# Layer 2's attention rows through DRAM instead of through TensorE, in a two-layer graph-attention kernel

**Trace summary.** The page is one execution under the profiler, slowest core; times in us unless marked ns, Lnnn a source line. Parts: engine busy times, 40 slices in busy tenths (PEclk is TensorE's granted clock), DMA queues, the critical chain, the costliest instruction groups (busy, mean ns, idle before and its releaser), DMA issues.

```text
span 367.9 us, 10667 instructions
## 1 busy us (share of the span) xinstructions
PE 347.6 (94%) x2801; PEld 330.5 (90%) x2801; DVE 320.6 (87%) x987; ACT 331.1 (90%) x1237; POOL 278.7 (76%) x307
## 2 busy tenths in 40 slices
PE   3868899999999999999999999999999999999984
PEld 3857799999999999999999999999999999997952
DVE  3588899899999989899999989999998988887765
ACT  3449999999999999999999999999999999999652
POOL 5467999997878777787878787787878788787620
PEclk9999999999999999999999999999999999999999
DMA  6677554545354554546354454435344243330112
GB/s 195 215 160 157 138 110 111 113 91 111 104 144 117 148 111 118 133 99 127 108 144 117 141 115 124 130 94 137 103 88 113 88 110 70 103 101 31 43 60 86
DMA packets 55114, 42.37 MB, mean 115 GB/s; under 512 B 20616, under 2 KB 46864, under 8 KB 55056
## 3 DMA queue, kind: packets, MB, share of 16 engines
q1 hardware_dynamic: 55040, 41.70, 44.2%
q10 hardware_dynamic: 16, 0.00, 0.0%
HBM read 31.07 MB, written 8.52 MB: 108 GB/s over the span
## 4 chain that ended last, share of the span: by engine, by line
POOL 45%; issue 28%; PE 14%; ACT 5%; DVE 4%; DMA 2%; POOLq 1%; SPq 0%; DVEq 0%; ACTq 0%
POOL h1T_lo L303 17%; POOL prob L281 13%; POOL zpre L290 8%; POOL rstd L261 4%; ACT e L356 2%; PE p_xl L501 2%; PE p_o L462 2%; PE p_o L477 1%; ACT z L408 1%; PE p_xl L553 1%; DMA maskT<-neg_mask 1%; PE p_xl L449 1%; DVE result L713 1%; PE p_xl L432 1%; PE p_hT L541 1%
## 5 line engine op out<-in xcount | busy, mean ns | idle before, releaser
L281 POOL TENSOR_TENSOR prob<-e,rden 128x512 f32<-128x512 f32 x64 | 66.7, 1042 | 49.9 <-DVE rden L707 48.7
L356 ACT ACTIVATE e<-z,minus_top 128x128 f32<-128x128 f32 x256 | 100.4, 413 | 0.0
L290 POOL TENSOR_TENSOR zpre<-arow,maskT 128x512 f32<-128x512 f32 x64 | 91.6, 1431 | 3.6 <-DMA maskT<-neg_mask 2.8
L303 POOL TENSOR_TENSOR h1T_lo<-h1T,h1T_hi 128x512 fp32r<-128x512 f32 x64 | 82.3, 1286 | 5.9 <-DVE h1T L588 5.9
L408 ACT ACTIVATE z<-zpre,xl 128x128 f32<-128x128 f32 x256 | 83.1, 419 | 0.7 <-POOL zpre L290 0.7
L462 PE MATMUL p_o<-probT,xl 128*128 128x128 f32 x512 | 68.7, 277 | 2.1 <-DVE h1T L588 2.1
L501 PE MATMUL p_xl<-w_hi,h1T_hi 128*128 128x258 f32 x256 | 69.3, 303 | 0.0
L462 PEld LDWEIGHTS p_o<-probT,xl 128*128 128x128 f32 x512 | 62.6, 192 | 3.0 <-issue 1.9
L501 PE MATMUL p_xl<-w_lo,h1T_hi 128*128 128x258 f32 x256 | 63.6, 281 | 0.0
L356 ACT ACTIVATION_READ_ACCUMULATOR e<-z,minus_top 128x1 f32 x256 | 54.7, 214 | 0.0
L501 PEld LDWEIGHTS p_xl<-w_hi,h1T_hi 128*128 128x128 f32 x256 | 48.6, 190 | 0.4 <-issue 0.4
(11 more groups left out here) (89 smaller groups left out, 927.0 us busy)
## 6 DMA issues: line engine op xcount, KB each, us to landing
arow<-a_scr SPq DMA_DIRECT2D x64, 256.0 KB, 3.9
out_dram<-result SPq DMA_DIRECT2D x64, 128.0 KB, 3.1
xs<-in_x_dram SPq DMA_DIRECT2D x15, 512.0 KB, 5.4
adj_raw<-in_adj_dram SPq DMA_DIRECT2D x16, 256.0 KB, 4.4
a_scr<-xl SPq DMA_DIRECT2D x64, 2.0 KB, 2.1
arow<-in_L_gnn_W_dram SPq DMA_DIRECT2D x2, 256.0 KB, 3.3
w<-in_L_gnn_W_dram SPq DMA_DIRECT2D x1, 512.0 KB, 7.2
xs<-in_x_dram SPq DMA_DIRECT2D x1, 384.0 KB, 5.6
```

Of the source, the lines that this page charges most:

```text
L281: pool.tensor_tensor(slots(prob[:, q]), slots(e[:, q]), rden[:, q].unsqueeze(2).to_broadcast([128, 4, 128]), ALU.mult)\
L290: pool.tensor_tensor(slots(zpre[:, q]), arow[:, b % 4].rearrange("p (s a) -> p a s", a=4), maskT[:, g % MS, c].unsqueeze(1).to_broadcast([ ...
L303: pool.tensor_tensor(h1T_lo[:, q], h1T[:, q], h1T_hi[:, q].bitcast(fp32), ALU.subtract)\
L356: last = act.activation(e[:, q, its], z[:, q, its], ACT.Exp, bias=minus_top[:, q, a:a + 1], accum_out=den[:, q, a:a + 1])
```

**Timings so far.**

| | before |
|---|---|
| time, median of 3 | 371.5 us |
| the profiled execution: its time | 369.68 us |
| its span in the trace | 367.9 us |
| TensorE products busy | 347.6 us (94%), 2801 instructions |
| TensorE weight loads busy | 330.5 us (90%) |
| VectorE busy | 320.6 us (87%) |
| ScalarE busy | 331.1 us (90%) |
| GpSimd busy | 278.7 us (76%) |
| DMA queue q1 | 55040 packets, 41.70 MB, 44.2% of 16 engines |

**Computes.**

```python
def gat_layer(x, mask, W, a_src, a_dst, bias, concat):
    B, N, _ = x.shape
    H, F = a_src.shape
    xl = (x @ W).reshape(B, N, H, F)
    asrc = jnp.einsum('bnhf,hf->bnh', xl, a_src)
    adst = jnp.einsum('bnhf,hf->bnh', xl, a_dst)
    e = jax.nn.leaky_relu(asrc[:, :, None, :] + adst[:, None, :, :], 0.2)
    e = jnp.where(mask[..., None], e, -1e9)
    attn = jax.nn.softmax(e, axis=1)
    out = jnp.einsum('bsdh,bshf->bdhf', attn, xl)
    out = out.reshape(B, N, H * F) if concat else out.mean(axis=2)
    return out + bias

mask = (adj > 0) | jnp.eye(N, dtype=bool)[None]
h = jnp.maximum(_layernorm(x, axis=-1), 0.0)
h = jax.nn.elu(gat_layer(h, mask, W1, att_src1, att_dst1, b1, concat=True))
h = gat_layer(h, mask, W2, att_src2, att_dst2, b2, concat=False)
return x + h
```

**Change tried.** Layer 2's source column of a group goes the way that layer 1's goes: GpSimd gathers the four columns (`cols2`, 16 bytes a node), SyncE writes them to DRAM (`a2_scr`) and reads them back broadcast (`arow2`), GpSimd adds the mask for each graph (`zpre2`), and ScalarE's leaky ReLU reads that from SBUF instead of PSUM. The last group's four rows come from TensorE: VectorE scales the identity by the column, and a product with ones sums it over the partitions, beside a product that brings the mask. Graph 0's layer 1 row is made so too, and its mask is added by VectorE. The sums of W2 times the attention vectors move from VectorE's reduction to ScalarE's accumulation, 8 instructions. `ones` holds 1 instead of e, with the factor moved into the bias. All stages get new offsets and a new order within a step, on all engines; the result now waits for the transpose two graphs on, and that transpose no longer waits for the result before.

```diff
         def _(pool):
...
-                if t % G == 0 and group((t - 24) // G):
-                    g = (t - 24) // G
-                    wait(pool, "xl2_ready", G * (g + 1))
-                    wait(pool, "rows2_done", g - 1)
-                    split(xl2[:, g % 3, :, DO], cols2_res[:, :], [cols2_part[:, g % 2, NP * p:NP * p + 4] for p in range(3)],
-                          3 * g, "cols2_step", "cols2_ready")
+                if t % G == 0 and group((t + 4) // G) and (t + 4) // G < NG - 1:
+                    g = (t + 4) // G
+                    wait(pool, "xl2_ready", G * (g + 1))
+                    wait(pool, f"col2_out{g % 2}", 16 * (g // 2))
+                    pool.tensor_copy(cols2[:, g % 2], xl2[:, g % 3, :, DO]).then_inc(S["cols2_ready"], 1)
+                b = t + 2
+                if graph(b) and b < NB - G:
+                    wait(pool, f"row2_in{g % 2}", 16 * (g // 2 + 1))
+                    wait(pool, f"maskT_in{g % 2}", 16 * (g // 2 + 1))
+                    wait(pool, "z2_ready", b - 1)
+                    pool.tensor_tensor(zpre2[:, q], arow2[:, g % 2].rearrange("p (s a) -> p a s", a=G)[:, c], maskT[:, g % MS, c], ALU.add)\
+                        .then_inc(S["zpre2_ready"], 1)
...
         def _(sp):
+                if t % G == 2 and group((t + 2) // G) and (t + 2) // G < NG - 1:
+                    g = (t + 2) // G
+                    wait(sp, "cols2_ready", g + 1)
+                    sp.dma_start(a2_scr[g], cols2[:, g % 2]).then_inc(S[f"col2_out{g % 2}"], 16)
...
+                if t % G == 3 and group((t + 1) // G) and (t + 1) // G < NG - 1:
+                    g = (t + 1) // G
+                    wait(sp, f"col2_out{g % 2}", 16 * (g // 2 + 1))
+                    wait(sp, "zpre2_ready", G * (g - 1))
+                    sp.dma_start(arow2[:, g % 2], a2_scr[g].rearrange("s a -> (s a)").partition_broadcast(128))\
+                      .then_inc(S[f"row2_in{g % 2}"], 16)
...
         def _(act):
+            def w2_column(side):
+                act.wait_ge(S["w2_prod"], side + 1)
+                for h in range(H):
+                    last = act.activation(w2_prod[side][:, h], w2_prod[side][:, h], ACT.Copy,
+                                          accum_out=w2[:, h, DO + side:DO + side + 1])
+                last.then_inc(S["w2_att"], 1)
...
-                    act.activation(z2[:, q], p_o2[:, q, 0:128], ACT.Prelu, bias=xl2[:, g % 3, c, DO + 1:DO + 2], alpha=SLOPE)\
-                       .then_inc(S["z2_ready"], 1)
+                    act.activation(z2[:, q], zpre2[:, q] if b < NB - G else p_xl[:, q, 0:128], ACT.Prelu,
+                                   bias=xl2[:, g % 3, c, DO + 1:DO + 2], alpha=SLOPE).then_inc(S["z2_ready"], 1)
...
-                    act.activation(rows2[:, g % 2], p_rows2, ACT.Copy).then_inc(S["rows2_ready"], 1)
...
         def _(pe):
-                    nc.tensor.transpose(p_rows2, cols2_part[:, g % 2], ident_bf[:, :]).then_inc(S["rows2_done"], 1)
...
-                    nc.tensor.matmul(p_o2[:, q, 0:128], ident_bf[:, :], maskT[:, g % MS, c, :], start=True, stop=False)
-                    nc.tensor.matmul(p_o2[:, q, 0:128], pick[:, c, :], rows2[:, g % 2], start=False, stop=True)\
-                      .then_inc(S["score2_done"], 1)
...
+                if t == -18:
+                    pe.wait_ge(S["diag0_ready"], 1)
+                    pe.wait_ge(S["const_ready"], 2)
+                    nc.tensor.matmul(p_turn[:, :], ones[:, :], zpre[:, 1], start=True, stop=True).then_inc(S["row0_done"], 1)
...
+                if t == 56:
+                    pe.wait_ge(S["diag2_ready3"], 1)
+                    wait(pe, "z2_ready", 62)
+                    nc.tensor.matmul(p_xl[:, 1, 0:128], ident_bf[:, :], maskT[:, (NG - 1) % MS, G - 1, :], start=True, stop=False)
+                    nc.tensor.matmul(p_xl[:, 1, 0:128], ones[:, :], hn[:, 1, 0:128], start=False, stop=True)\
+                      .then_inc(S["score2_done3"], 1)
...
-                    wait(pe, "result_ready", b - 1)
-                    if b == 0:
-                        wait(pe, "z2_ready", 1)
-                    if b == 1:
-                        wait(pe, "z2_ready", 2)
+                    wait(pe, "e2T_ready", b - 1)
                     nc.tensor.transpose(p_o2[:, q, 0:128], e2[:, q], ident[:, :]).then_inc(S["turn2_done"], 1)
...
         def _(dve):
+                if t == -18:
+                    dve.wait_ge(S["row0_done"], 1)
+                    dve.wait_ge(S["maskT_in0"], 16)
+                    dve.tensor_tensor(slots(zpre[:, 0]), slots(p_turn[:, :]),
+                                      maskT[:, 0, 0].unsqueeze(1).to_broadcast([128, 4, 128]), ALU.add).then_inc(S["sum0_ready"], 1)
...
+                    wait(dve, "turn2_done", min(b + 3, NB))
```

More of the change, by code:

```diff
@@ L89, in preln_gat_residual_kernel @@
         xl2 = sb("xl2", [128, 3, G, YW])
[L90 to L92 removed]
+        cols2 = sb("cols2", [128, 2, G])
+        arow2 = sb("arow2", [128, 2, G * N])
+        zpre2 = sb("zpre2", [128, 2, N])
         z2 = sb("z2", [128, 2, N])
@@ L159, in body @@
             def body(t):
[L160 to L172, removed]
+                b = t - 6
+                if graph(b):
+                    wait(sp, "result_ready", b + 1)
+                    sp.dma_start(out[b], result[:, b % 4]).then_inc(S[f"stored{b % 4}"], 16)
+                b = t + 12
+                if graph(b) and b > 0:
+                    wait(sp, f"acol_out{b % 4}", 16 * ((b + 3) // 4))
+                    wait(sp, "zpre_ready", b - 4)
+                    sp.dma_start(arow[:, b % 4], a_scr[b].rearrange("s a -> (s a)").partition_broadcast(128))\
+                      .then_inc(S[f"arow_in{b % 4}"], 16)
+                if t % G == 2 and group((t + 14) // G):
+                    g = (t + 14) // G
                     if g >= 1:
@@ L175, in body @@
                         load_adj(g)
-                b = t - 20
-                if graph(b):
+                if t % G == 0 and group((t + 20) // G):
+                    g = (t + 20) // G
+                    if g >= 2:
+                        load_x(g)
+                if t % G == 3 and group((t + 1) // G) and (t + 1) // G < NG - 1:
[4 more added lines that the diff above has]
+                      .then_inc(S[f"row2_in{g % 2}"], 16)
+                b = t + 14
+                if graph(b) and b > 0:
                     wait(sp, "xl0_ready", b + 1)
                     sp.dma_start(a_scr[b], xl[:, b % XS, 0, FEAT:XW]).then_inc(S[f"acol_out{b % 4}"], 16)
[L180 to L189, removed]
+                if t % G == 0 and group((t + 12) // G):
+                    g = (t + 12) // G
+                    wait(sp, "mask_ready", g + 1)
+                    wait(sp, "zpre2_ready", G * (g - MS + 1))
+                    wait(sp, "zpre_ready", G * (g - MS + 1) - 1)
+                    sp.dma_start(maskT[:, g % MS], neg_mask[:, g % 2].rearrange("p c n -> p (c n)"), transpose=True)\
+                      .then_inc(S[f"maskT_in{g % 2}"], 16)
+                if t % G == 2 and group((t + 2) // G) and (t + 2) // G < NG - 1:
+                    g = (t + 2) // G
+                    wait(sp, "cols2_ready", g + 1)
+                    sp.dma_start(a2_scr[g], cols2[:, g % 2]).then_inc(S[f"col2_out{g % 2}"], 16)
             for c in range(KC):
@@ L262, in layernorm_scale @@
                     .then_inc(S["rstd_ready"], 1)
[L264 to L271, removed]
-            def body(t):
-                b = t - 18
-                if graph(b):
-                    q = b % 2
-                    if b == 0:
[L278 to L297, removed]
+            def body(t):
+                b = t + 8
                 if graph(b):
@@ new lines, in body @@
+                if t == -13:
+                    w2_products()
+                if t == -20:
+                    w1_low()
+                b = t + 13
+                if graph(b) and b > 0:
+                    g, c = b // G, b % G
+                    q = b % 2
+                    if b == 1:
+                        pool.wait_ge(S["row0_done"], 1)
+                    wait(pool, f"arow_in{b % 4}", 16 * ((b + 3) // 4))
+                    wait(pool, f"maskT_in{g % 2}", 16 * (g // 2 + 1))
+                    wait(pool, "z_ready", b - 1)
+                    pool.tensor_tensor(slots(zpre[:, q]), arow[:, b % 4].rearrange("p (s a) -> p a s", a=4),
+                                       maskT[:, g % MS, c].unsqueeze(1).to_broadcast([128, 4, 128]), ALU.add)\
+                        .then_inc(S["zpre_ready"], 1)
@@ new lines, in body @@
+                if t % G == 3 and group((t + 17) // G):
+                    g = (t + 17) // G
+                    layernorm_scale(g)
+                if t == -11:
+                    w2_low()
+                b = t + 11
+                if graph(b):
+                    q = b % 2
+                    wait(pool, "rden_ready", b + 1)
+                    wait(pool, "turn_done", b - 1)
```

(257 more changed lines are left out.)

337 lines of the change are left out of this document (100 added, 237 removed).

**Forecast.** TensorE was taken to set the steady pace, with ScalarE 2% behind. Steady part, mask, W2 sums and end summed as 371.5 - 7 - 2 + 1 - 1 = 362.5 us; predicted 363 us, range 357 to 371.

**After the run.** The edit saved 3.1% of the run time.

The kernel after takes 359.2 us, the median of 4 runs (358.82 to 359.39), against 370.81 us (369.56 to 372.72) for the kernel before on the same chip: a ratio of 0.969, 95% interval 0.966 to 0.972. That is 11.6 us less; 363 us was predicted, with 357 to 371 as the range. The profiled execution took 358.82 us; its span is 357.0 us, 10.9 less than before.

What follows compares the result with a forecast made beforehand.

Steps and rivals of the forecast that it cites:

- TensorE loses 0.15 us a graph: Steady part: two bf16 products (0.07, 0.06 us) and a quarter of a 0.07 us transpose go, 9 us over 60 graphs.
- ScalarE will bind nearly as hard, so I count 7 of the 9: Steady part: ScalarE, left just under TensorE's new pace, lets only 7 of TensorE's 9 us come off the time.
- The 9 us: Steady part: TensorE's predicted saving, 60 graphs at 0.15 us, of which 7 us were counted.
- The mask goes out earlier, about 2 us at the start; ScalarE's W2 sums give 1 us back: Start: mask transfer no longer behind graph 0's row saves about 2 us; ScalarE's eight W2 sums may cost 1 us.
- About 1 us at the end: End: transposes wait for the earlier e2T copy, not the previous result, saving about 1 us over some five graphs.
- The way to the slower side, a row that lands too late for GpSimd: Row via DRAM some 1 us late in 15 groups: 15 us more, about 378 us; 0.12 for slower by over 1%.
- the 0.35 us estimated as a quarter of the large one: GpSimd's added 128x128 sum a graph: about 0.35 us, a quarter of the 128x512 sum's 1.40, held by its slack.

**Why the prediction was right.**

**The main cause.** TensorE set the pace of the steady part before. The change took layer 2's rows off it, two bf16 products a graph and a transpose per group of four, and the graphs then followed each other faster until ScalarE set the pace: 5.175 us a graph before and 5.008 after, between graph 12 and graph 52. The time from graph 0's `elu_exp` to graph 63's fell from 311.3 to 302.0 us, which is 9.3 of the 10.9 us by which the span got shorter. Three runs hold it. With two such products put back into the new kernel it took 365.9 us instead of 359.2. The old kernel, in its old order, with the products and the whole row path (split, transposes, ScalarE's row copies) left out and nothing in their place, took 361.0 us and needed 301.0 us for that part. With the row path alone left out it took 368.9 us.

**The order of the instructions.** The new order looks good in the waits: GpSimd's wait for `rden` fell from 48.7 to 6.2 us, VectorE's wait for layer 2's product from 22.0 to 0.5 us. Neither was on the path: the old order runs as fast in the steady part once TensorE has the same work, with 46.3 us of GpSimd's wait between 60 and 300 us.

**"TensorE loses 0.15 us a graph": too little.** The prediction added the pieces of the two products, 0.07 and 0.06 us, and a quarter of the transpose's 0.07. In the old order the graphs took 5.152 us without the row path and 4.964 us with the two products out as well: the products cost 0.19 us or more, not 0.13. Of that, 0.05 us are in the four products behind them, which took 0.53 us with them in front and 0.48 without; what makes those longer, no run here shows. In all, what TensorE lost was worth 5.175 - 4.964 = 0.21 us a graph or more in the old order.

**"ScalarE will bind nearly as hard, so I count 7 of the 9": right in kind, too careful in size.** ScalarE does bind: it went from 234.40 to 240.00 busy us in 240, and when 4 of layer 1's 12 products a graph, 0.48 us of TensorE, were left out of the kernel after, that took 359.9 us and 5.010 us a graph, no gain, with TensorE then waiting for ScalarE. It lets 0.167 of the 0.21 us through. What the prediction missed is that ScalarE's round did not get shorter. It lost the row copy, 0.18 us once in four graphs, but the leaky ReLU of layer 2 now reads SBUF instead of PSUM, and the instruction behind it starts 0.30 us after it instead of 0.25. By ScalarE's timeline before and then after:

```profile
185.20 0.39 ACT L334 ACTIVATE z<-p_o,xl 128x128 f32<-128x128 f32 x1
185.45 0.41 ACT L342 ACTIVATE hT_hi<-p_hT 128x256 fp32r<-128x256 f32 x1
```

```profile
184.44 0.62 ACT L367 ACTIVATE z<-zpre,xl 128x128 f32<-128x128 f32 x1
184.74 0.59 ACT L375 ACTIVATE hT_hi<-p_hT 128x256 fp32r<-128x256 f32 x1
```

The two cancel: with ScalarE full, a graph took 5.009 us in the old kernel without the products but with the row copies, 4.964 us without both, and 5.008 us after the change.

**The 9 us came out as 9.3, and that is in part luck.** Predicted were 7 us in the steady part, 1 at the start and 1 at the end; the span got shorter by 9.3, 0.3 and 1.3 us. The 9 of which 7 were to come through are 60 graphs at 0.15 us. What happened is a larger loss on TensorE, a limit on ScalarE that kept part of it back, and 0.167 us less a graph in the full pipeline, which makes 6.7 us between graph 12 and graph 52; the other 2.6 us lie where the pipeline fills and drains, in part because the new offsets start layer 2 later.

The Trainium skill (Perfetto Trace Analysis, Identifying the Most-Contended Engine) warns that the busy time of matmuls is a poor measure of how close TensorE is to its roofline and proposes, beside the share of the peak FLOPs, the busy time of the weight loads. The warning agrees with these traces: 240.00 us of 240 before and 239.86 after, where only in the first a lighter TensorE is worth something. The weight loads don't help here: 232.88 before, 235.88 after.

**"The mask goes out earlier, about 2 us at the start; ScalarE's W2 sums give 1 us back": both wrong, and it is luck that the two errors nearly cancel.** The start gave 0.3 us where the two together make 1. The mask's transfer had indeed been queued behind graph 0's column and row, but in the new order VectorE makes the mask later, from 20.54 us on instead of 15.76. By the chain of waits of the kernel after:

```profile
20.62 0.61 DVE neg_mask L723
...
21.25 1.32 SPq L191
```

The transfer is issued at 21.25 us, at 19.35 us before. So graph 0's `z` starts no earlier, by ScalarE's timeline of the kernel before and then of the kernel after:

```profile
25.12 1.26 ACT L408 ACTIVATE z<-zpre,xl 128x128 f32<-128x128 f32 x4
```

```profile
25.30 1.28 ACT L396 ACTIVATE z<-zpre,xl 128x128 f32<-128x128 f32 x4 [0.36 <-DVE zpre L757]
```

The eight sums of W2 on ScalarE run from 19.8 to 23.2 us, and ScalarE still has to wait 0.36 us for that mask's sum: they fit into time in which it had nothing to do.

**"About 1 us at the end": right in size, 1.3 us, its cause not shown.** With the transpose of e2 no longer behind the previous result, the results at the end follow each other faster. By the chain of waits before, and by the timeline after:

```profile
359.89 0.50 DVE result L713
...
361.42 0.50 DVE result L713
```

```profile
347.25 0.48 DVE L769 SCALAR_TENSOR_TENSOR result<-p_o,rden,xs 128x256 f32<-128x256 f32 x1
...
348.34 0.48 DVE L769 SCALAR_TENSOR_TENSOR result<-p_o,rden,xs 128x256 f32<-128x256 f32 x1 [0.16 <-PE p_o L545]
```

1.5 us from result to result became about 1.1 us. That this one wait did it was read from the traces and not tried alone; the last group's rows come another way as well, and the draining has eleven results in it instead of ten.

**The way to the slower side, a row that lands too late for GpSimd, did not open.** The broadcast read of a group's rows landed 4.7 us after its issue at the median, 6.9 us at the most, and GpSimd never waited for it. In the view of the line that adds mask and row, the idle time before it is one wait of 0.2 us, for ScalarE:

```profile
L285 POOL TENSOR_TENSOR zpre<-arow,maskT x60: 477/493/1040, 67.3 to 344.3; 128x128 f32<-128x128 f32 x60
```

The sum took 0.49 us instead of the 0.35 us estimated as a quarter of the large one, and GpSimd's slack held it.

**What to carry to other kernels.**

When one engine has no gap in the steady part, count what a change takes from that engine per round, by the time until the next piece takes over and not by the mean duration (0.07 and 0.06 us here, where the durations read 0.23 and 0.22 us). Then look at the pieces behind as well: here they shrank from 0.53 to 0.48 us, so that the two products were worth 0.19 us and not 0.13. Add up the next engine's round by the distances of its starts, what the change gives it included, since the gain ends there (5.01 us here). A total that agrees is no proof of its terms. And waits of the other engines can be long and cost nothing, as GpSimd's 46.3 us here.

**What the runs showed of the hardware.**

The durations that the profile records for ScalarE depend on whether ScalarE is held up. With the two products put back (TensorE the slower one) an exponential of 128x128 reads 0.39 us, by ScalarE's timeline:

```profile
183.91 0.39 ACT L406 ACTIVATE e<-z,minus_top 128x128 f32<-128x128 f32 x1
...
184.29 0.39 ACT L406 ACTIVATE e<-z,minus_top 128x128 f32<-128x128 f32 x1
```

In the kernel after, where ScalarE is at its limit, it reads 0.61 us, with the starts at the same distance, 0.39 us in both:

```profile
181.55 0.61 ACT L406 ACTIVATE e<-z,minus_top 128x128 f32<-128x128 f32 x1
...
181.94 0.61 ACT L406 ACTIVATE e<-z,minus_top 128x128 f32<-128x128 f32 x1
```

`elu_exp` shows the same in all kernels: a median of 598 to 601 ns in the three where TensorE had the work to be the slower one (before, before without the row path, after with the products back) and 780 to 910 ns in the four where ScalarE was full. So the longer durations are no slower ScalarE; what in the record makes them longer, no run here shows. The distance of the starts is what an instruction costs.
